# Another order for the lower rows of the last sweep in a graph-convolution kernel

## The edit

Two tables change. `LAST_LOW` gives the order of the pairs of tiles in the second part (row, pair of columns; `None` is the single tile (0, 0)), and `ROWS3` the order in which the rows end. `LOW_BANK` names the PSUM bank of each row's sum. The set of tiles is the same.

```diff
-        ROWS3 = [0, 9, 6, 1, 2, 5, 4, 3, 7, 8]
-        LOW_BANK = {6: 7, 0: 6, 9: 0, 1: 6, 5: 7, 2: 6, 4: 6, 3: 7, 7: 6, 8: 7}
+        ROWS3 = [0, 7, 9, 8, 1, 6, 2, 5, 4, 3]
+        LOW_BANK = {0: 6, 7: 7, 9: 0, 8: 6, 1: 7, 6: 6, 2: 7, 5: 6, 4: 7, 3: 6}
         UP, DIAG, LOW = range(3)
 
-        LAST_LOW = [(6, 2), None, (6, 1), (9, 0), (6, 0), (1, 0), (5, 2), (2, 0), (5, 1), (5, 0), (4, 1), (4, 0),
-                    (3, 1), (3, 0), (7, 3), (7, 2), (7, 1), (7, 0), (8, 3), (8, 2), (8, 1), (8, 0)]
+        LAST_LOW = [(7, 3), None, (7, 2), (7, 1), (7, 0), (9, 0), (8, 3), (8, 2), (8, 1), (8, 0), (1, 0),
+                    (6, 2), (6, 1), (6, 0), (2, 0), (5, 2), (5, 1), (5, 0), (4, 1), (4, 0), (3, 1), (3, 0)]
```

## The program it belongs to

```python
e = concat(ego_u + s_u * (diag_u * ego_u) @ W_u, ego_i + s_i * (diag_i * ego_i) @ W_i)
h = adj @ (adj.T @ e)
x = layernorm(x + layernorm(h) * gamma + beta + x)
# layer 1 on the new x
t1 = adj @ x
t2 = 2 * (adj @ t1) - x
t3 = 2 * (adj @ t2) - t1
out = x @ w[0] + t1 @ w[1] + t2 @ w[2] + t3 @ w[3]
x = layernorm(x + out + bias)
```

## Where the time went without the edit

| | before |
|---|---|
| median of 3 runs | 1171.22 us (1170.78 to 1171.57) |
| the profiled execution | 1171.22 us, span of the trace 1169.4 us |
| TensorE (PE) busy | 1084.5 us, 93% |
| VectorE (DVE) busy | 909.8 us, 78% |
| ScalarE (ACT) busy | 335.9 us, 29% |
| moved by the DMA engines | 340.33 MB, mean 291 GB/s |
| granted TensorE clock, mean | 0.99 of full speed |

### One profiled run, no edit

One profiled execution on the slowest core, in us unless ns is written; L12 is line 12 of the kernel. 1 busy time (PEld: TensorE's weight loads), 2 busy tenths in 40 slices (PEclk: granted clock), 3 DMA queues, 4 the chain that ended last, 5 costly groups with the idle time before them and its releaser, 6 DMA issues.

```text
span 1169.4 us, 13998 instructions
## 1 busy us (share of the span) xinstructions
PE 1084.5 (93%) x5050; PEld 469.1 (40%) x5050; DVE 909.8 (78%) x942; ACT 335.9 (29%) x600; POOL 264.1 (23%) x421
## 2 busy tenths in 40 slices
PE   6899999999999999667889999999899999989997
PEld 5444444444444544322323333443344444423332
DVE  2798798999989989598777776665576867667895
ACT  1556546645645645601111010000010000011111
POOL 0476645545435434420000000000000000001210
PEclk9999999999999999899999999999999999989999
DMA  9999999999999995999999999999789999999993
GB/s 279 269 281 304 296 278 306 296 279 309 280 296 290 273 291 154 215 234 347 276 346 347 334 330 310 297 295 263 215 262 339 332 348 338 348 297 304 324 350 108
DMA packets 366970, 340.33 MB, mean 291 GB/s; under 512 B 17500, under 2 KB 365700, under 8 KB 366932
## 3 DMA queue, kind: packets, MB, share of 16 engines
q1 hardware_dynamic: 257972, 232.24, 71.0%
q10 hardware_dynamic: 106496, 105.00, 31.1%
q0 software_dynamic: 2464, 2.59, 0.9%
HBM read 338.48 MB, written 1.31 MB: 291 GB/s over the span
## 4 chain that ended last, share of the span: by engine, by line
PE 55%; DVE 13%; SPq 11%; ACT 10%; issue 4%; DMA 3%; ACTq 2%; POOL 2%; DVEq 0%; POOLq 0%
PE bank L1258 26%; ACT terms L834 9%; SPq L377 6%; DVE turned L549 6%; PE bank L1326 5%; PE bank L1271 5%; SPq L366 4%; DMA shared<-in_adj 3%; PE bank L1128 2%; PE bank L1088 2%; PE bank L1116 2%; PE bank L1140 2%; PE bank L1100 2%; DVE shared L569 2%; ACTq L320 2%
## 5 line engine op out<-in xcount | busy, mean ns | idle before, releaser
L432 POOL COPY raw<-raw 32x512 f32<-32x512 f32 x320 | 195.3, 610 | 241.1 <-DVE raw L586 200.8
L1258 PE MATMUL bank<-turned,terms 128*128 128x512 f32 x528 | 235.4, 597 | 3.2 <-DVE turned L549 2.7
L569 DVE STREAM_TRANSPOSE shared<-shared 32x512 f32<-32x512 f32 x320 | 224.0, 700 | 4.1
L1088 PE MATMUL bank<-shared 128*64 128x256 f32 x1600 | 207.3, 387 | 9.6 <-DMA shared<-in_adj 9.3
L549 DVE STREAM_TRANSPOSE turned<-shared 128x2048 f32<-128x2048 f32 x70 | 160.3, 2301 | 61.2 <-PE bank L1258 34.2
L549 DVE STREAM_TRANSPOSE turned<-raw 128x2048 f32<-128x2048 f32 x70 | 160.0, 2298 | 52.6 <-PE bank L1258 37.4
L834 ACT COPY terms<-terms 32x512 f32<-32x512 f32 x320 | 197.0, 616 | 5.1 <-DVE terms L579 0.9
L1258 PEld LDWEIGHTS bank<-turned,terms 128*128 128x128 f32 x528 | 97.9, 190 | 131.1 <-issue 129.1
L1088 PEld LDWEIGHTS bank<-shared 128*64 128x64 f32 x1600 | 112.7, 137 | 91.3 <-issue 33.8
L325 POOL DMA_DIRECT2D out<-scratch x32 | 17.4, 551 | 576.3 <-DVE scratch L781 576.1
L1326 PE MATMUL bank<-turned,terms 128*64 128x512 f32 x360 | 97.0, 603 | 22.7 <-DVE turned L549 22.7
(11 more groups left out here) (158 smaller groups left out, 1097.9 us busy)
## 6 DMA issues: line engine op xcount, KB each, us to landing
shared<-in_adj SPq DMA_DIRECT2D x100, 1024.0 KB, 10.9
raw<-in_adj SPq DMA_DIRECT2D x100, 512.0 KB, 10.8
raw<-in_adj ACTq DMA_DIRECT2D x100, 512.0 KB, 12.4
shared<-in_adj SPq DMA_DIRECT2D x100, 512.0 KB, 10.1
shared<-in_adj ACTq DMA_DIRECT2D x100, 512.0 KB, 12.1
raw<-in_adj SPq DMA_DIRECT2D x80, 256.0 KB, 7.8
shared<-in_x SPq DMA_DIRECT2D x5, 256.0 KB, 4.5
xq<-in_x POOLq DMA_DIRECT2D x40, 32.0 KB, 6.1
```

Source lines behind the costliest of these rows:

```text
L432: last = nc.gpsimd.tensor_copy(moved[Q32 * c:Q32 * (c + 1), :, :, Q32 * q:Q32 * (q + 1)], beside[Q32 * q:Q32 * (q + 1), :, c, :, :])
L569: last = nc.vector.transpose(low_turned[Q32 * c:Q32 * (c + 1), :, :, Q32 * q:Q32 * (q + 1)], low[Q32 * q:Q32 * (q + 1), :, :, Q32 * c:Q32 ...
L1088: last = nc.tensor.matmul(t_bank[H * odd:H * (odd + 1), 0:PW], e[:, s * SB + b, :], panels[slot][:, s * SB + b, :], start=(k == 0 and b < ...
L1258: last = nc.tensor.matmul(sum_bank[parity][:, :], terms[:, c * GB + i, columns], turned[place][:, i * BANK:(i + 1) * BANK], start=(first a ...
```

## A guess before measuring

Loads were taken to bound pairs without a row's end (6.0 us), engines those with one (8.0 us). About 3 us given back against plus 1.5 us made minus 1.5 us, from 1171.2 to 1169.7 us, range 1164 to 1175.5.

## Timing with the edit

New time over old: 1.0063, so slower.

| | before | after |
|---|---|---|
| median of 6 runs | 1171.39 us (1168.65 to 1172.82) | 1178.57 us (1172.36 to 1182.84) |
| ratio to before | | 1.0063, 95% interval 1.004 to 1.0088 |
| the profiled execution | 1171.22 us, span 1169.4 us | 1176.35 us, span 1174.5 us |
| TensorE, VectorE, ScalarE busy | 1084.5, 909.8, 335.9 us | 1083.6, 909.4, 335.8 us |

The kernel became slower by 0.63% (7.4 us of 1171.4 by the ratio, 7.2 by the medians). The forecast was 1169.7 us, range 1164 to 1175.5. No engine is busy for longer, so what was added is waiting. The trace after holds 5.1 of the 7 us; it is one of the quicker executions of this kernel.

The account below looks back on a forecast made before the run.

Parts of the forecast that it names:

- about 3 of 4.6 us given back: Last stretch: spreading crowded row ends returns about 3 us of the 3.0 and 1.6 us of load time lost there.
- 13.35 us on a load: Late in the last stretch: the chain stood 13.35 us on a load, so lost load time reaches the end.
- 2.1 MB at 354 GB/s: Last stretch: loading a pair of tiles takes 6.0 us, which bounds a pair without a row's end.
- Spreading the row ends: Last stretch: five ends in the first eight pairs, two in the last eight, become spread; about 3 us given back.
- three neighbouring pairs still end rows: Last stretch: the reason why spreading gives back only about 3 of the 4.6 us.
- a pair with a row's end at 8.0 us: Last stretch: a pair that ends a row takes TensorE 8.0 us and is bound by the engines, not loads.
- The rival: Row ends: ScalarE's copies of turned columns wait behind issuing next loads, no load time won; 1175 us; slower given 0.26.
- The end, plus 1.5 us: Last four tiles: row 4's output work falls between them, over half of it hidden; adds 1.5 us.
- row 4's 4.3 us: Last four tiles: TensorE's output work for row 4, 4.3 us, over half hidden by tile gaps and VectorE's one row.

## Looking back

### Why the prediction was wrong

**What the change did.** It made the kernel slower by 7.4 us of 1171.4 (ratio 1.0063). The main cause is that it put the end of a one-pair row right behind the end of another row at three places (waits of 13.2 us in sum), where the kernel before had two (6.3 us). There ScalarE's square root for the first row stands in its program behind copies of the second row that wait for TensorE, and VectorE, which needs the root before it may go on transposing, stood for 4.34, 4.49 and 4.34 us. All of VectorE's waits for that root grew from 8.4 to 15.5 us, and TensorE, the busiest engine, then waited for transposed tiles for 8.6 us in this stage instead of 1.4. With the one-pair rows put inside longer rows, and nothing else of the end altered, the kernel took 1170.4 us, ratio 1.0001: 7.3 us came back (uncertain by 3.8 us). With the rows as changed and only the root moved ahead of the copies, it took 1172.8 us: 4.7 us came back (uncertain by 3.4 us). So the place of the root is shown to be a cause, and by the middle values it is more than half of the loss. What the rest is stays open: the difference between these two runs, 2.6 us, is about as large as its uncertainty. VectorE's remaining waits for the output work (1.2 to 1.4 us at each of the three places) don't show at TensorE, whose waits for transposed tiles were 0.6 us with only the root moved and none with the rows apart.

**The loads, "about 3 of 4.6 us given back".** Half right. The loads did flow better (347 instead of 298 GB/s between 1080 and 1090 us) and ran out earlier (214 instead of 297 GB/s between 1140 and 1150 us). But nothing came back for it: counted from the start of this stage, the last transpose began after 125.8 us before and after 125.6 us with the change, and from 1139.45 us to the last tile TensorE was then busy without a gap. The step that failed was to read 13.35 us on a load in the chain of waits as proof that lost load time reaches the end. Those 13.35 us are the time from the load's issue to its landing; VectorE was busy with other tiles for all but 0.65 us of them. About 0.65 us is therefore what faster loads could have saved at that place, not 3 us. VectorE waited for loads 4.8 us in the whole stage before the change (4.2 of them once, at its start), for TensorE 15.2 us and for ScalarE 8.4 us, and TensorE was busy without a gap from 1090 to 1130 us. A small slip beside it: 2.1 MB at 354 GB/s take 5.9 us, not 6.0; nothing hangs on it.

**Spreading the row ends.** This step failed most. The prediction counted how many rows end in a stretch, and took the even spacing for relief. What costs is the distance from one end to the next: with one pair between them, a chain across three engines closes (VectorE's variance, ScalarE's copies, TensorE's output work, the root, the next transpose). The new order is more even by count and has more such neighbours. The prediction even noted that three neighbouring pairs still end rows, but only as a reason for a smaller gain; it priced a pair with a row's end at 8.0 us of engine work and left out the waits between engines, which made TensorE wait 7.2 us longer for tiles in the trace.

**The rival.** The prediction's way to a slower kernel named ScalarE as the engine that would hold things up, with 1175 us, but by another mechanism: copies waiting behind the issue of loads. TensorE's waits for those copies (line L1010) fell from 6.0 to 3.5 us with the change. The mechanism that struck was a small ScalarE operation behind those copies.

**The end, plus 1.5 us.** TensorE needed 26.2 instead of 22.7 us for the last eight tiles, 3.5 us more: the forecast that over half of row 4's 4.3 us would be hidden there was wrong, as TensorE had only 0.8 us of idle time there before. But the work was moved and not added: ahead of these tiles TensorE had 4.9 us less to do. What of this reaches the time is not settled. Three comparisons of a long and a short row at the end (in the kernel before, in the order of the change, and with no rows one pair apart) gave 1.9, 2.3 and 2.6 us in favour of the long one, each smaller than its own uncertainty, and the last stage of the single traces doesn't agree in sign. About 2 us is the best estimate from these three; if it holds, the forecast of 1.5 us came near it by luck, since the hiding it rests on did not happen. The run that kept the short rows at the end and was still as fast as the kernel before shows that it isn't the main cause.

**The range.** 1164 to 1175.5 us missed the measured 1178.6 us. It was drawn around effects of 1 to 4 us and left no room for a wait that occurs at each of three places.

### What to carry to other kernels

When work is reordered in a program of several engines, write down for each engine the order in which its instructions now stand around each moved event, and look for a short operation that another engine needs behind one that waits; counts of work in a stretch don't show it. The sign in a profile is a tiny operation whose consumer waits a time many times its length: here 0.20 us of work and 4.3 us of waiting. The Trainium skill, "Perfetto Trace Analysis", section "Optimization Strategy", says to take the gaps of the limiting engine, find the semaphore behind each, and look for a way to have that dependency start sooner; that agrees with this case, where TensorE's gaps of 2.4 us led to a transpose, VectorE's gap of 4.3 us ahead of it led to the root, and moving the root gave back 4.7 us after the change and 2.0 us in the kernel before.

### What the runs showed of the hardware

A short stall of TensorE can cost twice. In the run with the root moved ahead, TensorE waited 2.19 us for a copy that ScalarE could only make once it had issued two loads (its queue was at them from 1088.06 us for 3.79 us), and then its matmuls ran at half speed. Timeline:

```profile
1088.06 3.79 ACTq L320 DMA_DIRECT2D raw<-in_adj  x2
...
1091.89 0.58 ACT L1010 COPY shared<-bank 64x512 f32<-64x512 f32 x1 [5.17 <-issue]
...
1092.53 1.97 PE L1436 MATMUL bank<-shared,w_p 64*64 64x512 f32 x2 [2.19 <-ACT shared L1010]
...
1094.42 3.68 PE L1271 MATMUL bank<-turned,terms 128*64 128x512 f32 x8
```

and the granted clock of this stretch:

```profile
1090.00:1100.00 10.00, 7.81 (x21) 2.84 (x22) 4.86 (x4) 1.85 (x3) 0.00 (x0) 0.66 1.10 348
```

The 8 records of a tile took 3.68 us where they take 1.94 elsewhere, and L1436 1.97 us where it takes 1.07: the lower of the clock's two levels, 1.2 instead of 2.4 GHz, for part of this stretch (mean 0.66). So 2.2 us of waiting were followed by over 2.6 us of slower work. What was not expected is that it doesn't always come. After row 0's end TensorE waits for the same copy in every trace, for 3.05 to 3.37 us. Before the change it was 3.37 us, and there the clock fell (0.67 from 1040 to 1050 us). In the kernel before with short rows last it waited as long and kept the full clock (1.00 in the same stretch, L1435 at 1.07 us):

```profile
1044.81 1.07 PE L1435 MATMUL bank<-shared,w_p 64*64 64x512 f32 x2 [3.12 <-ACT shared L1009]
```

Nor did the clock fall after TensorE's three waits of 2.4 us for transposed tiles in the trace after the change (1.00 in every stretch of 10 us from 1050 to 1160 us). Single traces of this kernel can therefore differ by two or three microseconds in the last stage for a reason that is not the order of the rows, and the last column of the table above is to be read with that in mind.
